# Gram quarters by ones and twos between other TensorE work, and pair copies by halves of a block

## What was changed

The pair copies of blocks 0 and 1 go by two quarters instead of four. On TensorE the eight Gram quarters of blocks 0 and 1 no longer run four in a row: the second halves of the two last tables, transposes, the dense part and the pair part of block 0 stand between them. The dense part of block 0 moves from behind table 6 to behind the selected stage, and VectorE's sum of its weights from table 5 to table 7. hidden2(1) goes behind two transposes, and hidden1_dense(2) behind gram(12). ScalarE and VectorE follow in their orders.

```diff
--- before.py
+++ after.py
@@ -64,14 +64,12 @@
 GROUPS = QS // Q
 
 
-
 TRANSPOSES_AT = {i: i - 2 for i in range(2, SEL)}
-DENSE_AFTER = 6
 
 ON_VECTOR = (9, 11)
 
 
-PARTS = [[(0, 4)], [(0, 4)], [(0, 2), (2, 2)], [(0, 2), (2, 1), (3, 1)]]
+PARTS = [[(0, 2), (2, 2)], [(0, 2), (2, 2)], [(0, 2), (2, 2)], [(0, 2), (2, 1), (3, 1)]]
 
 
 def gram_place(c, quarter):
@@ -400,24 +398,27 @@
                     last = nc.tensor.matmul(ps_sel[i], tbl_lo[i % 2][:, k, :], onehot[i % 2][:, k, :],
                                             start=False, stop=(k == KSEL - 1))
                 last.then_inc(sel_psum, 1)
-                if i == DENSE_AFTER:
-                    pe.wait_ge(w1_dense_sum, 1)
-                    hidden1_dense(0)
             transposes(8)
 
             pe.wait_ge(sel_feat, SEL)
             pe.wait_ge(dense_feat, 1)
-            for n in range(4):
-                gram(n)
-            for i in SPLIT:
-                selected_half(i, 1)
+            gram(0)
+            gram(1)
+            selected_half(WHOLE, 1)
+            gram(2)
+            gram(3)
+            selected_half(SEL - 1, 1)
             transposes(9)
+            pe.wait_ge(w1_dense_sum, 1)
+            hidden1_dense(0)
+
+            pe.wait_ge(sel_feat, SEL + len(SPLIT))
+            gram(4)
+            gram(5)
             pe.wait_ge(w1_in, 16)
             hidden1_pairs(0)
-
-            pe.wait_ge(sel_feat, SEL + len(SPLIT))
-            for n in range(4, 8):
-                gram(n)
+            gram(6)
+            gram(7)
             pe.wait_ge(w2_in, 16)
             hidden2(0)
             transposes(10)
@@ -428,11 +429,11 @@
             hidden1_pairs(1)
             gram(10)
             gram(11)
-            hidden2(1)
             transposes(12)
             transposes(13)
+            hidden2(1)
+            gram(12)
             hidden1_dense(2)
-            gram(12)
             gram(13)
             transposes(14)
             hidden1_pairs(2)
@@ -556,22 +557,26 @@
             onehot_half(SEL - 1, 1)
             act.wait_ge(b1_in, 16)
             tails_of(0, 0)
+            heads_of(0, 0)
             selected_features_half(WHOLE, 1)
-            heads_of(0, 0)
+            tails_of(0, 1)
             selected_features_half(SEL - 1, 1)
+            heads_of(0, 1)
+            tails_of(1, 0)
             hidden1(0)
-            tails_of(1, 0)
             heads_of(1, 0)
+            tails_of(1, 1)
+            heads_of(1, 1)
             wide_features(10)
             tails_of(2, 0)
             hidden1(1)
             heads_of(2, 0)
             tails_of(2, 1)
+            wide_features(12)
             heads_of(2, 1)
-            wide_features(12)
             wide_features(13)
+            tails_of(3, 0)
             wide_features(14)
-            tails_of(3, 0)
             hidden1(2)
             heads_of(3, 0)
             tails_of(3, 1)
@@ -658,7 +663,7 @@
                     own = slice(step * HALF, (step + 1) * HALF)
                     nc.vector.tensor_tensor(tbl_lo[i % 2][:, own], sel_tbl[i % 3][:, own],
                                             tbl_hi[i % 2][:, own].bitcast(F32), ALU.subtract).then_inc(lo_done, 1)
-                if i == DENSE_AFTER - 1:
+                if i == WHOLE - 1:
                     dve.wait_ge(w1_dense_in, 16)
                     nc.vector.tensor_tensor(w1_dense[:], w1_dense2[:, 0, :], w1_dense2[:, 1, :],
                                             ALU.add).then_inc(w1_dense_sum, 1)
@@ -676,21 +681,25 @@
             dve.wait_ge(w3_in, 32)
             tails_of(0, 0)
             heads_of(0, 0)
+            tails_of(0, 1)
+            heads_of(0, 1)
             wide_features(9)
+            tails_of(1, 0)
+            heads_of(1, 0)
             hidden1(0)
-            tails_of(1, 0)
+            tails_of(1, 1)
             output_sum(0)
-            heads_of(1, 0)
+            heads_of(1, 1)
             wide_features(11)
+            output(0)
             tails_of(2, 0)
             heads_of(2, 0)
             hidden1(1)
-            output(0)
             tails_of(2, 1)
             output_sum(1)
             heads_of(2, 1)
+            output(1)
             tails_of(3, 0)
-            output(1)
             heads_of(3, 0)
             hidden1(2)
             tails_of(3, 1)
```

## The program it belongs to

```python
e = stack([tbl_f[ids[:, f]] for f in range(26)], axis=1)
combined = concatenate([dense[:, None, :], e], axis=1)          # 512 x 27 x 128
inter = einsum('bfd,bgd->bfg', combined, combined)[:, TRIU_I, TRIU_J]
h = concatenate([dense, inter, dense], axis=1)                  # 512 x 607
h = maximum(h @ W_top1 + b_top1, 0)                             # 512
h = maximum(h @ W_top2 + b_top2, 0)                             # 256
y = h @ W_top3                                                  # 1
```

## Where the time went without the edit

| | before |
|---|---|
| time, median of 3 (lowest to highest) | 152.95 us (152.1 to 154.45) |
| the profiled execution: time | 151.41 us |
| the profiled execution: span | 149.1 us |
| mean granted TensorE clock | 0.851 |
| TensorE matmul busy | 102.9 us (69%) |
| VectorE busy | 77.9 us (52%) |
| ScalarE busy | 74.4 us (50%) |
| GpSimd busy | 62.1 us (42%) |

### One profiled run, no edit

The page is one execution under the profiler, slowest core; times in us unless marked ns, Lnnn a source line. Parts: engine busy times, 40 slices in busy tenths (PEclk is TensorE's granted clock), DMA queues, the critical chain, the costliest instruction groups (busy, mean ns, idle before and its releaser), DMA issues. The chain is left out here.

```text
span 149.1 us, 3517 instructions
## 1 busy us (share of the span) xinstructions
PE 102.9 (69%) x1484; PEld 85.3 (57%) x1484; DVE 77.9 (52%) x161; ACT 74.4 (50%) x179; POOL 62.1 (42%) x69
## 2 busy tenths in 40 slices
PE   6769993000005934999879463779977999999793
PEld 5447772000003723787658352669966898898782
DVE  1597950004007048995896570048115999796511
ACT  3369920002028059991893729045405887596410
POOL 2777777777767237774676747100000000000000
PEclk9999999755555598799999955557999999999999
DMA  3999687111111602764981111000000000000000
GB/s 90 260 383 374 229 288 258 53 53 53 53 53 45 235 7 54 264 213 140 388 294 49 44 40 48 26 7 0 0 4 4 4 4 4 4 2 4 0 0 1
DMA packets 6527, 15.04 MB, mean 101 GB/s; under 512 B 1776, under 2 KB 2288, under 8 KB 6384
## 3 DMA queue, kind: packets, MB, share of 16 engines
q1 hardware_dynamic: 4464, 10.63, 20.2%
q0 software_dynamic: 2048, 4.20, 9.6%
HBM read 14.82 MB, written 0.00 MB: 99 GB/s over the span
## 5 line engine op out<-in xcount | busy, mean ns | idle before, releaser
L285 POOL DMA_INDIRECT rows<-in_tables,idx x64 | 61.6, 962 | 29.1 <-issue 17.7
L396 PE MATMUL ps_gram<-onehot,tbl_hi 128*128 128x512 f32 x64 | 23.0, 497 | 29.8 <-ACT tbl_hi L518 23.7
L652 DVE TENSOR_TENSOR onehot<-sel_ids,ps_gram 128x1536 fp32r<-128x1536 int32 x16 | 28.0, 1749 | 23.4 <-remote 21.2
L396 PEld LDWEIGHTS ps_gram<-onehot,tbl_hi 128*128 128x128 f32 x64 | 13.5, 232 | 36.8 <-ACT tbl_hi L518 24.5
L226 DVE COPY pairs<-ps_gram 32x64 f32<-32x64 f32 (+1 forms) x48 | 11.8, 246 | 17.3 <-PE ps_gram L315 16.6
L315 PE MATMUL ps_gram<-feat 128*32 128x27 f32 x1024 | 14.0, 205 | 8.2 <-issue 4.9
L400 PE MATMUL ps_gram<-onehot,tbl_lo 128*128 128x512 f32 x64 | 18.1, 425 | 1.0 <-issue 1.0
L315 PEld LDWEIGHTS ps_gram<-feat 128*32 128x32 f32 x1024 | 12.5, 123 | 10.4 <-issue 5.7
L226 ACT COPY pairs<-ps_gram 32x64 f32<-32x64 f32 (+1 forms) x48 | 10.5, 219 | 15.0 <-PE ps_gram L315 14.5
L659 DVE TENSOR_TENSOR tbl_lo<-sel_tbl,tbl_hi 128x512 fp32r<-128x512 f32 x16 | 11.1, 693 | 12.2 <-ACT tbl_hi L518 11.6
L400 PEld LDWEIGHTS ps_gram<-onehot,tbl_lo 128*128 128x128 f32 x64 | 13.9, 217 | 4.3 <-issue 0.9
(11 more groups left out here) (40 smaller groups left out, 90.1 us busy)
## 6 DMA issues: line engine op xcount, KB each, us to landing
sel_tbl<-in_sel_tbl SPq DMA_DIRECT2D x9, 512.0 KB
sel_ids<-in_sel_ids SPq DMA_DIRECT2D x10, 256.0 KB, 3.7
rows<-in_tables,idx POOLq DMA_INDIRECT x64
w_pairs<-in_w_pairs SPq DMA_DIRECT2D x1, 1024.0 KB
sel_tbl<-in_sel_tbl SPq DMA_DIRECT2D x2, 256.0 KB, 3.9
w_dense<-in_w_dense SPq DMA_DIRECT2D x1, 512.0 KB
w<-in_w SPq DMA_DIRECT2D x1, 512.0 KB
dense_t<-in_dense_t SPq DMA_DIRECT2D x1, 256.0 KB
```

Source lines behind the costliest of these rows:

```text
L285: pool.indirect_dma_start(out=rows[c % 2][:, n, :], out_offset=None, in_=tables_d, in_offset=bass.IndirectOffsetOnAxis(ap=idx[:, col:col + ...
L396: nc.tensor.matmul(ps_sel[i], tbl_hi[i % 2][:, k, :], onehot[i % 2][:, k, :], start=(k == 0), stop=False)
L652: nc.vector.tensor_tensor(onehot[i % 2][:, k0:k1, :], sel_ids[:, i, :].unsqueeze(1).to_broadcast(shape), row_number_ps[:, k0:k1].unsqueeze ...
```

## Timing with the edit

Change in run time: -3.0%.

The change makes the kernel faster: 147.74 us (147.05 to 148.63) against 152.76 us (151.72 to 154.94), ratio 0.970, 95% interval 0.9667 to 0.9733. The forecast was 150.5 us with a range from 148.0 to 153.2, so the direction was right and the size about half of what came.

The account below looks back on a forecast made before the run. Behind the selected stage TensorE was taken to carry the path, losing 4.9 us in five gaps read as late instructions. Terms -3.0 + 1.16 - 0.4 - 0.2 = -2.4 us gave 150.5 us, between 148.0 and 153.2.

Parts of the forecast that it names:

- the gaps of 1.06 and 1.95 us: TensorE idle after 208 Gram matmuls and before the last 72 of 256-matmul rows; claimed to go, -3.0 us.
- quarters 2 and 3 would gain 0.4 us from a higher clock: Second pair of Gram quarters, with half a table ahead of it, should run nearer full clock, -0.4 us.
- The wait of 0.16 us in block 1: A wait in block 1, claimed to go with the splitting of the pair copies; -0.2 us in the sum.
- blocks 2 and 3 have no such gaps: Blocks 2 and 3, whose Gram quarters already stand by ones and twos, were claimed to have none of the gaps.
- the dense part of block 0 is free in the selected stage: Free there since TensorE waited for tbl_hi anyway; moved behind that stage, claimed to add 1.16 us.
- the shorter pair copies add about 2 us of work in a block: 32 copies of about 0.22 us replace 16 of 0.30 per block and engine; first half overlaps TensorE, counted 0.
- the early gaps of the first quarter, 1.9 us: Gaps within 47 matmuls of the first Gram quarter's start, claimed to stay, 1.9 us.
- The slower outcome that was named: Gaps only move, dense part's 1.16 us and one block's 2 us of copies add: about 156.2 us; 7% slower by over 2%.

## Looking back

### Why the prediction was right in direction and too small in size

The main cause of the measured outcome: in rows of 256 Gram matmuls TensorE stopped with no wait that the profile shows, and the change breaks these rows up with longer work, after which the stops are gone. Two traces of before and after with the same start of the first Gram matmul differ by 5.1 us, and 3.5 us of it are two such gaps, 1.53 and 1.96 us long. With the spacing of the quarters of blocks 0 and 1 alone undone, the changed kernel took 152.22 us instead of 148.91 us beside it, 2.6 us more by their ratios to the kernel before; its trace has the gap of block 1 back with 2.45 us, and 0.89 us of waiting for pair copies. That the spacing does it is shown. That late instructions are what stops TensorE is argued: the gaps name no releaser, the one of block 1 came behind exactly 184 matmuls in five different traces (1.84 to 2.45 us long), and a packet of the instruction queue lies 2.3 to 3.0 us ahead of its end in each.

Point by point:

- That the gaps of 1.06 and 1.95 us would go, 3.0 us: right, and undersized. In a second profile of before they were 1.53 and 1.96 us, in a kernel with the same first rows and only the later blocks reordered 1.81 and 1.84. From traces in which the first Gram matmul starts at the same 92.11 us, quarters 0 to 3 gained 1.83 us and quarters 4 to 7 gained 2.03 us, 3.9 together; the forecast, with 0.4 us for the clock, was 3.4.
- That quarters 2 and 3 would gain 0.4 us from a higher clock: right, a little too large. Without their gaps quarters 0 to 3 took 4.78 us before, at a granted clock of 0.50, and 4.48 us after, 0.3 us less, with 0.71 in quarters 2 and 3. The wait of 0.16 us in block 1 went too.
- That blocks 2 and 3 have no such gaps: this is the step that failed. It was read from one profile, which lay 1.35 us under the kernel's median. The second profile has 0.34 and 0.92 us of gaps and 0.44 us of waiting for ScalarE in block 2, and between the pair parts of blocks 1 and 2 it took 12.66 us, where the first profile took 10.95 and the kernel after 10.88. So that stretch shrank by 1.78 us from this execution, which the sum did not have; from the execution that the forecast was read from it shrank by 0.1 us. The reorder of the later blocks was given no term at all; with TensorE's old order there the changed kernel took 149.63 us against 148.42, and 11.80 us for this stretch, 0.86 of it one wait for ScalarE.
- That the dense part of block 0 is free in the selected stage and costs its length behind it, 1.16 us: right in sign. It lies on the path with 0.99 us, but with it moved back the trace behind the first Gram matmul is only 0.5 us shorter, as TensorE then waits 0.36 us for pair copies; the medians are 147.56 us against 148.91. The best variant measured is the change without this part of it.
- That the shorter pair copies add about 2 us of work in a block and cost nothing on the path: right for the kernel as changed, but not of themselves. With TensorE's program as before they made TensorE wait 1.78 us for ScalarE, and the ratio was 1.0092 where the kernel before against itself gave 1.0074. VectorE's busy time rose by 5.3 us in all and the kernel still gained.
- That the early gaps of the first quarter, 1.9 us, stay: right, 1.8 us in all three profiles of the kernel after, within 0.1 us.

Together: stretch by stretch along TensorE's program, the two traces with the same start give -1.83 - 0.21 + 0.99 - 2.03 + 0.03 - 0.24 - 1.78 - 0.03 = -5.1 us, where the forecast had -2.4 us. Of the 2.7 us between them 1.8 are the later blocks and about 0.5 the longer gap in the first block. (The slower outcome that was named, with no gap gone and the dense part's 1.16 us and 2 us of copies on top of 152.95 us, adds up to 156.1 us and not to 156.2.) The outcome that came, faster by more than 2%, had been given 33%. The range was too tight at its lower end for a kernel whose own executions lay between 151.55 and 156.37 us on one chip.

### What to carry to other kernels

Idle time that names no releaser, inside a row of hundreds of matmuls of some 10 ns, can be a cost that mere reordering takes away: here longer matmuls between rows of 128 took 3.5 us of it out. Before saying that a stretch has no gaps, look at where the profiled execution lies among the kernel's times; if it lies at the fast end, as here with 151.41 us, its gaps may be smaller than the usual ones. And a reorder on one engine may pay only if the engine that feeds it is reordered with it (1.36 us of waiting here for a copy that ScalarE did behind one round of pair copies).

### What the runs showed of the hardware that was not expected

- The gap in the second row of 256 Gram matmuls came behind 184 of them in five traces of four kernels, whose copies and orders differ, with 1.84 to 2.45 us. In all five TensorE's own program is the same up to there but for the place of one dense part, and the gap comes behind its first 722 matmuls. In the kernel after, the same count is reached 56 matmuls into quarters 6 and 7, and no gap comes there. So the place in the program alone does not make the gap; whether the count in the row does was not tried.
- Behind the longest of these gaps, 2.45 us, the granted clock fell from 1.00 to 0.54 for the next 1.1 us, and the second layer behind it took 3.16 us instead of 1.99. Behind the gaps of 1.84 to 2.05 us in the other four traces the granted clock stayed at 1.00.
- The end of the selected stage hangs on more than its work. In the profile of the kernel after, TensorE's half table was done at 83.2 us and ScalarE idle from 84.4 us, yet its copy began at 88.84 us (4.47 us, put down to "remote"). In two other kernels the first Gram matmul started only at 95.4 and 95.9 us instead of about 92, and then no gap at all came in the first quarters, so that the second half tables began 1.0 us later in the one, and 1.2 us earlier in the other, than in the kernels they are compared with (97.77 against 96.77 us, and 99.00 against 100.21 us in the kernel before). What holds ScalarE there was not tried.
